# A rolled loop of turns written out, and a convolution's third kernel row on array quarters

## The diff under test

The loop over turns 6 to 14 is written out. The convolution of a batch is now three full-height taps for each image. After every second batch the third kernel row of both batches is computed with matmuls of 64 partitions: the even batch on the lower 64 partitions, the odd one on the upper 64, and the two images on the two halves of the columns. The weights of the third row are loaded for both halves. In the lists the two batches of a pair stand beside each other.

```diff
-        pe=(57.29, 62.98, 82.72, 94.73, 103.22, 107.54, 129.95, 137.06,),
-        act=(64.53, 68.79, 87.6, 105.73, 108.1, 114.92, 139.88, 150.85,))),
+        pe=(63.37, 63.38, 82.72, 82.73, 103.22, 103.23, 129.95, 129.96,),
+        act=(68.53, 68.79, 89.5, 89.6, 110.1, 114.92, 139.88, 150.85,))),
...
             turn(FIRST_TURN, True)
-            with eng.Fori(FIRST_TURN + 1, PAIRS - 1) as n:
-                turn(n, True)
-            for n in range(PAIRS - 1, TURNS):
+            for n in range(FIRST_TURN + 1, TURNS):
                 turn(n, True)
...
+                load(conv_raw[h, 3:6, :], conv[2].rearrange("x ci co -> ci x co"))
...
-            load(conv_raw[64:128, 3:6, :], conv[2].rearrange("x ci co -> ci x co"))
...
-                    for t in range(6):
-                        r0, dx = CROWS * b + t // 3, t % 3
+                    for dx in range(3):
                         for i in range(2):
-                            ins = pe.matmul(dst[64 * i:64 * i + 64, 0:CBL], conv_w[:, t, :],
-                                            xpad[:, i, r0:r0 + CROWS, dx:dx + HW], start=(t == 0), stop=(t == 5))
+                            pe.matmul(dst[64 * i:64 * i + 64, 0:CBL], conv_w[:, dx, :],
+                                      xpad[:, i, CROWS * b:CROWS * b + CROWS, dx:dx + HW], start=(dx == 0), stop=False)
+                    if b % 2 == 0:
+                        return
+
+                    for dx in range(3):
+                        for half in range(2):
+                            h = slice(64 * half, 64 * half + 64)
+                            r0 = CROWS * (b - 1 + half) + 2 - half
+                            for i in range(2):
+                                ins = pe.matmul(bank_of(n, name, b - 1 + half)[64 * i:64 * i + 64, 0:CBL], conv_w[h, 3 + dx, :],
+                                                xpad[h, i, r0:r0 + CROWS, dx:dx + HW], start=False, stop=(dx == 2))
+                            if dx == 2 and half == 0:
+                                ins.then_inc(S[f"pre_full{place(n, (name, b - 1))[0]}"], 1)
...
-WEIGHT_LOADS = 2 * 10 + 2 + 2 + 4
+WEIGHT_LOADS = 2 * 11 + 1 + 2 + 4
```

## What the kernel has to compute

```python
x = x + relu(conv3x3(group_norm(x), kernel * 1.001 / (abs(kernel) + 0.001)))
t = to_tokens(x)
t = t + attention(layer_norm(t))          # K: softmax over tokens, Q: softmax over each head's 8 channels
y = layer_norm(t)
top_w, top_i = top_k(y @ Wg + bg, 2);  w = dense(softmax(top_w), top_i)
out = t + sum(w[:, e:e+1] * (gelu(y @ W1[e] + b1[e]) @ W2[e] + b2[e]) for e in range(8))
```

## Baseline

| what | value |
|---|---|
| median of three runs | 3213.05 us |
| the profiled execution, its own time | 3204.83 us |
| the profiled execution, span | 3202.8 us |
| TensorE busy | 2707.0 us (85%) |
| VectorE / ScalarE / GpSimd busy | 69% / 60% / 58% |
| convolution matmuls (L989), records, busy | 3072, 532.8 us |
| idle before the transposes of L1099, part put down to "issue" | 43.4 us |
| instructions executed | 64864 |

### Profiler output for the unedited kernel

One profiled execution on the slowest core, in us unless ns is written; L12 is line 12 of the kernel. 1 busy time (PEld: TensorE's weight loads), 2 busy tenths in 40 slices (PEclk: granted clock), 3 DMA queues, 4 the chain that ended last, 5 costly groups with the idle time before them and its releaser, 6 DMA issues. The chain is left out here.

```text
span 3202.8 us, 64864 instructions
## 1 busy us (share of the span) xinstructions
PE 2707.0 (85%) x19054; PEld 1442.0 (45%) x19054; DVE 2209.5 (69%) x5060; ACT 1932.6 (60%) x3314; POOL 1871.2 (58%) x1837
## 2 busy tenths in 40 slices
PE   2878696899898989898988989898999977589996
PEld 2545454454544444454545444444545443134342
DVE  3688889877878686876878786868787875123222
ACT  2445353566766666666666666566676645368884
POOL 0015444365756657575747565675757575767777
PEclk9988797999999999999999999999999988799998
DMA  9304324243525251524344352615261412244442
GB/s 235 102 27 113 89 66 133 67 115 103 143 87 153 65 162 60 159 75 142 98 127 119 99 144 71 165 59 161 64 172 53 139 58 83 83 111 133 124 110 59
DMA packets 406884, 346.63 MB, mean 108 GB/s; under 512 B 258189, under 2 KB 347028, under 8 KB 400656
## 3 DMA queue, kind: packets, MB, share of 16 engines
q1 hardware_dynamic: 343632, 260.62, 30.6%
q0 software_dynamic: 53760, 78.84, 7.3%
q10 hardware_dynamic: 9088, 2.47, 0.5%
HBM read 261.66 MB, written 147.47 MB: 128 GB/s over the span
## 5 line engine op out<-in xcount | busy, mean ns | idle before, releaser
L734 POOL DMA_INDIRECT rows<-R,place_at x784 | 810.7, 1034 | 434.3 <-issue 281.1
L740 POOL DMA_INDIRECT out<-o_sb,xb x624 | 654.7, 1049 | 518.2 <-DVE o_sb L1576 354.5
L989 PE MATMUL psum<-xpad,conv_w 128*64 128x392 f32 x3072 | 532.8, 498 | 21.5 <-ACT xpad L817 19.9
L893 ACT ACTIVATE h_sb<-psum,w2b 128x512 f32<-128x512 f32 x624 | 395.1, 687 | 215.5 <-PE psum L1081 199.3
L1081 PE MATMUL psum<-xts,w1b 64*128 64x512 f32 x1248 | 385.4, 696 | 22.4 <-ACT h_sb L893 20.9
L989 PEld LDWEIGHTS psum<-xpad,conv_w 128*64 128x64 f32 x3072 | 213.8, 136 | 334.3 <-issue 314.5
L1090 PE MATMUL psum<-h_sb,w2b 128*64 128x512 f32 x1248 | 319.9, 619 | 15.9 <-ACT h_sb L893 15.5
L740 POOL DMA_INDIRECT out<-o_sb,xpad x272 | 269.4, 990 | 96.3 <-issue 82.0
L716 POOL TENSOR_TENSOR QT<-QT,q_sum 112x512 f32<-112x512 f32 x112 | 123.3, 1123 | 253.2 <-DVE q_sum L1523 252.2
L1012 PE MATMUL psum<-WT,conv_y 128*112 128x256 f32 x896 | 228.2, 391 | 13.6 <-DVE conv_y L1281 8.0
L976 PE MATMUL psum<-ident,raw 112*128 112x112 f32 x896 | 137.1, 298 | 98.9 <-ACT xpad L842 35.9
(11 more groups left out here) (230 smaller groups left out, 5211.5 us busy)
## 6 DMA issues: line engine op xcount, KB each, us to landing
rows<-rows SPq DMA_DIRECT2D x236, 264.0 KB, 6.1
xb<-rows SPq DMA_DIRECT2D x156, 264.0 KB
x_tok<-in_x SPq DMA_DIRECT2D x16, 1568.0 KB
w2b<-w2x SPq DMA_DIRECT2D x312, 65.0 KB
w1b<-w1x SPq DMA_DIRECT2D x312, 64.2 KB
xpad<-rows SPq DMA_DIRECT2D x68, 264.0 KB, 2.8
raw<-in_x SPq DMA_DIRECT2D x32, 448.0 KB
raw<-in_x SPq DMA_DIRECT2D x32, 440.0 KB
```

Source lines behind the costliest of these rows:

```text
L734: pool.indirect_dma_start(rows[:, :], bass.IndirectOffsetOnAxis(ap=place_at[:, j:j + 1], axis=0), R[:, j, :], None) \
L740: pool.indirect_dma_start(out_rows, bass.IndirectOffsetOnAxis(ap=block_rows[:, t, COL_ID:COL_ID + 1].bitcast(U32), axis=0), tokens[:, t, : ...
L893: act.activation(h_sb[:, e, q, :], psum[:, HB0 + e, :], ACT.Gelu, bias=w2b[:, i, e, 2 * C + q:2 * C + q + 1]).then_inc(S["h_ready"], 1)
L989: ins = pe.matmul(dst[64 * i:64 * i + 64, 0:CBL], conv_w[:, t, :], xpad[:, i, r0:r0 + CROWS, dx:dx + HW], start=(t == 0), stop=(t == 5))
```

## On the chip

About level: a run takes 0.46% more time than it did.

The kernel after takes 3228.96 us (median of 15 runs, 3216.96 to 3239.91), the one before 3215.28 us beside it (15 runs). The ratio is 1.0046 with a 95% interval of 1.0033 to 1.0059: about half a per cent slower, where 3100 us had been forecast. The profiled execution of after spans 3227.2 us. TensorE's busy time fell from 2707.0 to 2667.5 us only, and its mean granted clock from 0.936 to 0.910 of full speed.

What follows compares the result with a forecast made beforehand. TensorE was taken to bound the kernel where the change acts. About 54 us from loop edges and 92 us from the convolution made 146 us; about three quarters, 113 us, were kept, giving 3100 us, between 3050 and 3160.

Steps and rivals of the forecast that it cites:

- Straight code has no edge, eight edges are 54 us: Back edge of the loop over turns: written out, eight edges vanish, saving about 54 us.
- the 6.8 us of the sum: Cost per loop edge on TensorE: about 5.4 us on issue plus some 1.4 us of slow transposes and hidden layer.
- The third row of a pair costs 2.1 us if all four quarters overlap: Convolution on TensorE: half-height matmuls of two batches take 2.08 us, saving 2.1 us a pair and 8.3 us a turn.
- TensorE is the busiest engine, so time taken from it should mostly come off the end: From 1600 to 1800 us TensorE is busy 181.6 of 200 us, so its savings should mostly shorten the kernel.
- In turns 0 to 4 little comes, since VectorE is the busier: Turns without blocks: VectorE busy 171 against TensorE's 139 of 200 us, so little saving was claimed there.
- The paired batches are evacuated later: Convolution pairs: later evacuation was one reason why not all of the 146 us would reach the end; no separate size.
- The discount of a quarter on the sum of 146 us: Whole kernel: about three quarters of 146 us kept, 113 us, for TensorE's wait for QT and later evacuation.
- the convolution's 92 us: Convolution in the eleven turns with blocks (5 to 15): saving of 8.3 us a turn, 92 us in all.

## Afterwards

### Why the prediction was wrong

The main cause: taking convolution work from TensorE won almost nothing at the end, although TensorE was busy nine tenths of a turn with blocks, and the places that the convolution's batches had to take for it cost more than it won. With the loop written out and the third kernel row left out altogether, 16.7 us of TensorE's work a turn, twice what the change saves, the kernel took 3152 us against 3161 us with the whole convolution; the intervals overlap. With the loop written out, the new places and the old arithmetic it took 3308 us, 147 us more than with the loop alone; the quarters gave 79 of these back, since at these places their work delays the transposing of the keys (its third batch comes 24.6 us into an early turn with the old arithmetic, 22.9 us with the quarters). The net 68 us more than ate the 56 us of the written-out loop.

Point by point:

- "Straight code has no edge, eight edges are 54 us": right. With the loop written out alone the time fell from 3217.0 to 3161.0 us, and the waits on "issue" at the loop's edge were gone. In the profiled executions a turn fell by 5.5 us and not by the 6.8 us of the sum. The Trainium skill, "Runtime: NRT & Kernel Launch", section "Instruction fetch mechanics", says that a taken branch breaks the sequential prefetch of instructions; the trace fits, with 4.6 to 6.0 us on "issue" at each edge, but does not show what the engine waited for.
- "The third row of a pair costs 2.1 us if all four quarters overlap": right in size, 2.21 us, so a pair takes 6.4 us instead of 8.3.
- "TensorE is the busiest engine, so time taken from it should mostly come off the end" (three quarters of the sum): this is the step that failed. Busy time compares engines; it does not say how long the next path is. In eight turns with blocks the kernel without the third row had TensorE busy 93 us less and took 15 us less. The difference reappeared as waits for VectorE and ScalarE. With idle matmuls put into its wait for GpSimd's product QT as well, so that the half clock behind it was gone, the turn stayed at 167.1 us. By the traces the longest path then runs for 78 us of a turn through GpSimd's indirect DMA instructions; no run tests this.
- "In turns 0 to 4 little comes, since VectorE is the busier": too kind. The turns before the blocks went from 135.0 to 145.9 us each, 44 us in all. The first batch had filled TensorE's wait for the exponential of the keys; moved behind it, the wait of 4.6 us lay bare, and the pair delayed the third batch of transposed keys by 4 us. Later TensorE idled 5.2 us before the expert gate, where it had idled 0.4 us behind 8.1 us of convolution, and the gate then took 14.6 us instead of 9.0. VectorE, which the prediction rightly had as the busier there, waited 22.8 us more for TensorE in two such turns, as much as these grew.
- The granted clock was not in the sum, beyond the loop's edges. Eleven idle matmuls a turn, put into the waits for the exponential and for the gate in the early turns alone, brought the kernel after from 3229 to 3201 us with more work: the clock, 0.79 in these turns, was 0.87 again as before the change. That gave back 7.5 of the 10.9 us a turn.
- "The paired batches are evacuated later" was named but given no price. When the first batch was put back before the exponential, the third batch of keys waited 2.1 us for ScalarE to empty the PSUM bank that the batch now holds until its pair is complete, and nothing was won (3232 us).
- The discount of a quarter on the sum of 146 us was a guess about how much would be absorbed. The runs show no such share of the convolution's 92 us: with quarters for two pairs at the old places, 4.2 us a turn less work, the kernel took 3180 us, 19 us more than with the loop alone. In that kernel one batch's bank is also emptied later, so the 19 us are not the quarters' alone.

What the runs leave open: whether it is GpSimd's list that makes the floor of 167 to 169 us in a turn with blocks; no run took work from GpSimd. The place of the first pair alone does not explain the loss: with the pair before the transposing of the keys the kernel still took 3233 us. The shares of place and clock add up only roughly, since each new wait also changes the clock.

The best versions were simpler than the change: the loop written out alone (3161 us), and the same with six idle matmuls in TensorE's wait for GpSimd's product QT (3150 us, 0.9791 of before, interval 0.9772 to 0.9811).

### What to carry to other kernels

Before work is made cheaper on an engine that is 90% busy, leave that work out in a run and see whether the time moves; here 16.7 us a turn left out moved a turn by 2 us, and the convolution's part of the change could have been dropped for the price of one run. In a list of steps that fill each other's waits, a step that is moved to suit its partner opens the wait that it had filled, and in these traces an opened wait of 4 to 5 us on TensorE also slowed the matmuls behind it. Make the two parts of a change separately: one of them was worth 56 us.

### What the runs showed of the hardware that was not expected

Less work on TensorE made a chain through TensorE longer. Without the third kernel row the early turns took 139.0 us instead of 135.0, with 37 us less busy time in four turns and a granted clock of 0.81 instead of 0.87. Extra matmuls, overwritten afterwards, made the kernel after 28 us faster; but in four other kernels such matmuls gave nothing clear or cost time (3149 against 3152 us, 3186 against 3180 us, 3170 against 3161 us, 3207 against 3201 us).

Four quarters of the array did run at once on float32: twelve matmuls of 64x392 on 64x64 quarters in 2.21 us, where twelve of 128x392 on two column halves take 4.17 us. The Trainium skill, "TensorEngine Tiling (Array Packing)", section "Tiling Modes", says that a change of the tiling mode drains the engine. No such drain can be made out here: six full-height matmuls behind others of the same form take 2.20 us, as long as the twelve on quarters behind a change of form (turn 3 of after):

```profile
475.98 2.20 PE L986 MATMUL psum<-xpad,conv_w 128*64 128x392 f32 x12 [0.72 <-ACT xpad L815]
478.11 2.21 PE L996 MATMUL psum<-xpad,conv_w 64*64 64x392 f32 x24
```
